# Two moves in a fused adaLN block: who loads the first key weights, and how the keys' square sums become a row

**Profiler page.** One profiled execution on the slowest core, in us unless ns is written; L12 is line 12 of the kernel. 1 busy time (PEld: TensorE's weight loads), 2 busy tenths in 40 slices (PEclk: granted clock), 3 DMA queues, 4 the chain that ended last, 5 costly groups with the idle time before them and its releaser, 6 DMA issues.

```text
span 210.1 us, 4098 instructions; the slowest of 8 cores (208.1 to 210.1 us)
## 1 busy us (share of the span) xinstructions
PE 202.9 (97%) x1336; PEld 182.7 (87%) x1336; DVE 159.0 (76%) x414; ACT 134.3 (64%) x315; POOL 0.9 (0%) x8
## 2 busy tenths in 40 slices
PE   6969999999999999999999999999999999999994
PEld 6858999999999999998888888888888888886964
DVE  1774875667786865998578987898897997886793
ACT  4131645455444455747798989988999889779540
POOL 1000000000000000000000000000000000000000
PEclk9997999999999999999999999999999999999999
DMA  5999598778889999938595779969989723323101
GB/s 111 285 308 308 194 345 253 232 203 271 204 169 221 363 303 271 355 57 286 202 263 171 152 112 369 312 144 317 263 118 250 281 63 90 101 58 111 36 0 50
DMA packets 17444, 43.08 MB, mean 205 GB/s; under 512 B 2192, under 2 KB 2704, under 8 KB 16784
## 3 DMA queue, kind: packets, MB, share of 16 engines
q1 hardware_dynamic: 15408, 36.00, 61.0%
q10 hardware_dynamic: 2016, 6.82, 9.3%
HBM read 42.55 MB, written 0.26 MB: 204 GB/s over the span
## 4 chain that ended last, share of the span: by engine, by line
PE 90%; DMA 4%; DVE 3%; SPq 1%; issue 1%; ACT 0%; DVEq 0%
PE bank L934 21%; PE bank L868 21%; PE bank L863 14%; PE bank L978 9%; PE bank L968 7%; PE bank L950 7%; DMA wv_raw<-wmod_early 4%; PE bank L958 3%; PE bank L887 2%; PE bank L1081 1%; PE bank L984 1%; PE bank L1003 1%; DVE early L557 1%; PE bank L859 1%; PE bank L1075 1%
## 5 line engine op out<-in xcount | busy, mean ns | idle before, releaser
L934 PE MATMUL bank<-w_hi,hcat 128*128 128x512 f32 x128 | 45.3, 435 | 0.1
L868 PE MATMUL bank<-hcat,w_hi 128*128 128x256 f32 x240 | 45.0, 288 | 0.0
L868 PEld LDWEIGHTS bank<-hcat,w_hi 128*128 128x128 f32 x240 | 37.2, 191 | 0.0
L868 PE MATMUL bank<-hcat,w_lo 128*128 128x256 f32 x120 | 33.9, 283 | 0.0
L863 PE MATMUL bank<-h,w_raw 128*128 128x128 f32 x256 | 31.3, 275 | 0.0
L863 PEld LDWEIGHTS bank<-h,w_raw 128*128 128x128 f32 x256 | 30.1, 192 | 0.1
L371 ACT ACTIVATE work<-kT 128x512 f32<-128x512 f32 x15 | 9.5, 632 | 30.3 <-DVE kT L603 30.3
L934 PEld LDWEIGHTS bank<-w_hi,hcat 128*128 128x128 f32 x128 | 23.8, 189 | 4.8 <-issue 0.4
L934 PE MATMUL bank<-w_lo,hcat 128*128 128x512 f32 x64 | 25.3, 395 | 0.0
L611 DVE TENSOR_SCALAR qT<-bank,vec,gain 128x128 f32<-128x128 f32 x32 | 11.7, 406 | 17.3 <-ACT work L364 15.8
L428 ACT ACTIVATE work<-work,negmax,rms 128x256 f32<-128x256 f32 x32 | 19.2, 599 | 5.9 <-DVE negmax L690 5.4
(11 more groups left out here) (145 smaller groups left out, 338.1 us busy)
## 6 DMA issues: line engine op xcount, KB each, us to landing
wv_raw<-wv SPq DMA_DIRECT2D x32, 256.0 KB, 7.0
wo_raw<-wo SPq DMA_DIRECT2D x32, 256.0 KB, 4.1
w_raw<-wk SPq DMA_DIRECT2D x13, 512.0 KB, 5.6
w_raw<-wq ACTq DMA_DIRECT2D x13, 512.0 KB, 7.2
w_raw<-wmod_late SPq DMA_DIRECT2D x4, 1024.0 KB, 7.6
w_raw<-wk SPq DMA_DIRECT2D x6, 256.0 KB, 11.3
w_raw<-wq SPq DMA_DIRECT2D x3, 512.0 KB, 12.3
wv_raw<-wmod_early SPq DMA_DIRECT2D x4, 256.0 KB, 7.8
```

The costliest lines, as they stand in the source:

```text
L868: last = mm(k_place(n), lhs[:, s, n % 2, k, :], hcat[:, k, rhs], start=k == 0 and i == 0, stop=k == KT - 1 and i == 2)
L934: last = mm(v_bank[t][:, :], hcat[:, k, lhs], rhs[:, s], start=k == 0 and i == 0, stop=k == KT - 1 and i == 2)
```

**Timings so far.**

| what | before |
|---|---|
| time, median of 3 runs | 211.39 us (210.98 to 211.99) |
| time of the profiled execution | 211.91 us |
| its span, slowest core | 210.1 us |
| spans of the eight cores | 208.1 to 210.1 us |
| TensorE (PE) busy | 202.9 us, 97% |
| VectorE (DVE) busy | 159.0 us, 76% |
| ScalarE (ACT) busy | 134.3 us, 64% |
| DMA, mean over the span | 205 GB/s |

**Computes.**

```python
mod = (_silu(L0_c) @ L0_wmod).reshape(L0_c.shape[0], 6, 1, -1)
sa, ca, ga, sb, cb, gb = (mod[:, 0], mod[:, 1], mod[:, 2], mod[:, 3], mod[:, 4], mod[:, 5])
...
h = _layernorm(x, axis=-1) * (1 + ca) + sa
# attention: 32 heads of 128; rms_norm runs over all 4096 columns of a token
q = h @ Wq + bq
k = h @ Wk + bk
v = h @ Wv + bv
q = rms_norm(q, gq)
k = rms_norm(k, gk)
...
attn = softmax((q @ k.T) * scale)      # per head
out = (attn @ v) @ Wo + bo
x = x + ga * out
# then a second layernorm with sb, cb and a linear layer with a LoRA term, gated by gb
```

**Change tried.** Five things change:

- The two 256 KB loads of the first key weights are issued by ScalarE, right after its square root for the first layernorm, no longer by SyncE between chunks 2 and 3.
- The first keys' matmuls on tile 0 of `h` come ahead of everything of chunk 2.
- Of chunk 2, row tiles 2 and 3 are done directly on TensorE, only 0 and 1 on VectorE (before, all four on VectorE).
- The 18 warm-up matmuls become 14, and 5 more behind the variance.
- The keys' square sums are taken as a row by one 128x256 matmul; its variance, root, reciprocal and Newton step are done on 128x256 tiles; the `diag` step and ScalarE's copy of `rk` go. The last queries' `gain_q` moves ahead of the reciprocal. `rms` now holds one column, and VectorE adds the two halves of the queries' sums first.

```diff
@@ -43,10 +43,10 @@
 PROBS = 3
 AHEAD = 3
 LEAD = 6
-WARM = 18
+WARM, WARM_NORM = 14, 5
 HALVED = (0, KT - 1)
 
-WEIGHED = (0, 2, KT, KT - 1)
+WEIGHED = (0, 2, 2, KT - 1)
 
 SA, CA, GA, SB, CB, GB = range(6)
 LATE = (GA, GB, SB, CB)
@@ -276,8 +277,6 @@
                 sp.dma_start(x_sb[:, t, :], x[t * P:(t + 1) * P, :]).then_inc(x_in[t], 16)
             for i in range(KT - 1):
                 load_mod1(i)
-            for n in range(2):
-                sp.dma_start(first_k[:, n], wk[0, :, n]).then_inc(head_in[0][n], 16)
             load_mod1(KT - 1)
             for i in range(1, 3):
                 load_stream(i)
@@ -336,6 +335,8 @@
             nc.scalar.activation(silu[:, 0], c_sb[:, :], ACT.Exp, scale=-1.0).then_inc(c_exp, 1)
             act.wait_ge(var_ready, 1)
             nc.scalar.activation(norm[:, 1], norm[:, 0], ACT.Sqrt).then_inc(root_ready, 1)
+            for n in range(2):
+                act.dma_start(first_k[:, n], wk[0, :, n]).then_inc(head_in[0][n], 16)
 
             def hi_w(p):
                 act.wait_ge(raw_in[SLOT["k", p]], LANDED["k", p])
@@ -409,8 +410,10 @@
                 square_k(p)
             square_q(PAIRS - 1)
             nc.scalar.activation(table[:, 1:2], ones[:, 0:1], ACT.Sqrt)
+            act.wait_ge(rk_var_ready, 1)
+            nc.scalar.activation(rk[:, :], rk_var[:, :], ACT.Sqrt).then_inc(rk_root, 1)
             act.wait_ge(rms_var, 1)
-            nc.scalar.activation(rms[:, 1], rms[:, 0], ACT.Sqrt).then_inc(rms_root, 1)
+            nc.scalar.activation(rms[:, 1, 0:1], rms[:, 0, 0:1], ACT.Sqrt).then_inc(rms_root, 1)
             nc.scalar.activation(table[:, 2:3], ones[:, 0:1], ACT.Exp)
             hi_wv(5)
             hi_wv(6)
@@ -453,8 +456,6 @@
                 nc.scalar.activation(prob[n % PROBS], prob[n % PROBS], ACT.Copy, scale=rowinv[:, n % 2:n % 2 + 1]).then_inc(prob_ready, 1)
 
             copy_v(0)
-            act.wait_ge(rk_mm, 1)
-            nc.scalar.activation(rk[:, :], rk_bank[:, 0:S], ACT.Copy).then_inc(rk_ready, 1)
             exp(0)
             exp(1)
             normalise(0)
@@ -581,8 +582,6 @@
             weigh1(2, 0)
             weigh1(2, 1)
             modulation1(1)
-            weigh1(2, 2)
-            weigh1(2, 3)
             split_h(0)
             modulation1(2)
             split_h(1)
@@ -662,19 +661,27 @@
             dve.wait_ge(k_summed, PAIRS - 1)
             nc.vector.tensor_tensor(acc_k[:, 0:S], acc_k[:, 0:S], acc_k[:, S:], ALU.add).then_inc(k_summed, 1)
             add_last_q(1)
+            dve.wait_ge(q_summed, NG + 1)
+            nc.vector.tensor_tensor(acc_q[:, 0:OWN], acc_q[:, 0:OWN], acc_q[:, OWN:S], ALU.add).then_inc(q_summed, 1)
             lo_wv(3)
 
+            dve.wait_ge(rk_mm, 1)
+            nc.vector.tensor_scalar(rk_var[:, :], rk_bank[:, 0:S], 1.0 / INNER, RMS_EPS, ALU.mult, ALU.add).then_inc(rk_var_ready, 1)
             dve.wait_ge(rms_mm, 1)
-            nc.vector.tensor_scalar(rms[:, 0], rms_bank[:, 0:(TT + 1) * P:P], 1.0 / INNER, RMS_EPS, ALU.mult, ALU.add).then_inc(rms_var, 1)
+            nc.vector.tensor_scalar(rms[:, 0, 0:1], rms_bank[:, 0:1], 1.0 / INNER, RMS_EPS, ALU.mult, ALU.add).then_inc(rms_var, 1)
+            gain_q(PAIRS - 1)
+            dve.wait_ge(rk_var_ready, 1)
+            dve.wait_ge(rk_root, 1)
+            link(nc.vector.reciprocal(rk[:, :], rk[:, :]))
+            link(nc.vector.tensor_tensor(rk_step, rk[:, :], rk[:, :], ALU.mult))
+            link(nc.vector.scalar_tensor_tensor(out=rk_step, in0=rk_step, scalar=-0.5, in1=rk_var[:, :], op0=ALU.mult, op1=ALU.mult))
+            nc.vector.scalar_tensor_tensor(out=rk[:, :], in0=rk_step, scalar=1.5, in1=rk[:, :], op0=ALU.add, op1=ALU.mult).then_inc(rk_ready, 1)
             dve.wait_ge(rms_var, 1)
             dve.wait_ge(rms_root, 1)
-            link(nc.vector.reciprocal(rms[:, 2], rms[:, 1]))
-            link(newton(rms[:, 2], rms[:, 0], rms[:, 3]))
-            for t in range(TT):
-                nc.vector.tensor_scalar(diag[:, t], ident[:], rms[:, 2, t:t + 1], None, ALU.mult).then_inc(diag_ready, 1)
-            nc.vector.tensor_scalar(rms[:, 4, 0:1], rms[:, 2, TT:TT + 1], SOFTMAX_SCALE, None, ALU.mult).then_inc(rms_ready, 1)
-            nc.vector.tensor_scalar(rms[:, 4, 1:2], rms[:, 2, TT:TT + 1], -SOFTMAX_SCALE, None, ALU.mult).then_inc(rms_ready, 1)
-            gain_q(PAIRS - 1)
+            link(nc.vector.reciprocal(rms[:, 2, 0:1], rms[:, 1, 0:1]))
+            link(newton(rms[:, 2, 0:1], rms[:, 0, 0:1], rms[:, 3, 0:1]))
+            for i, factor in enumerate((SOFTMAX_SCALE, -SOFTMAX_SCALE)):
+                nc.vector.tensor_scalar(rms[:, 4, i:i + 1], rms[:, 2, 0:1], factor, None, ALU.mult).then_inc(rms_ready, 1)
             lo_wv(4)
             lo_wv(5)
             dve.wait_ge(rms_ready, 2)
@@ -857,7 +864,7 @@
                 pe.wait_ge(mod1_weighed, sum(WEIGHED[1:i + 1]))
                 for m in range(2):
                     mm(mod1_place(i, m), mod1_acc[:, i - 1, m * P:(m + 1) * P], ones[:],
-                       start=WEIGHED[i] == KT, stop=True).then_inc(mod1_done[m], 1)
+                       start=False, stop=True).then_inc(mod1_done[m], 1)
 
             def queries(n, k):
                 return mm(q_place(n), raw_pair[:, SLOT["q", n // 2], n % 2, k, :], h[:, k, 0:OWN], start=k == 0, stop=k == KT - 1)
@@ -870,6 +877,9 @@
 
             pe.wait_ge(const_ready, 3)
             for i in range(WARM):
+                mm(bank[4][:, 0:P], ones[:], ident[:], start=True, stop=True)
+            pe.wait_ge(var_ready, 1)
+            for i in range(WARM_NORM):
                 mm(bank[4][:, 0:P], ones[:], ident[:], start=True, stop=True)
             pe.wait_ge(silu_ready, 1)
             columns(0, range(KT // 2))
@@ -889,8 +899,11 @@
 
             columns(1, range(WEIGHED[1], KT))
             sum1(1)
+            for n in range(2):
+                first_keys(n, range(1))
+            columns(2, range(WEIGHED[2], KT))
             sum1(2)
-            for tiles in (range(2), range(2, 3)):
+            for tiles in (range(1, 2), range(2, 3)):
                 for n in range(2):
                     first_keys(n, tiles)
             columns(3, range(WEIGHED[3], KT))
@@ -1022,22 +1035,15 @@
                 last.then_inc(mod2_mm, 1)
                 mm(gate2_bank[:, :], ones[:], mod_acc[:, L_GB], start=True, stop=True).then_inc(gate2_mm, 1)
 
-            def sum_squares(i, blocks):
-
-                for j, block in enumerate(blocks):
-                    last = mm(rms_bank[:, i * P:(i + 1) * P], block, ones[:], start=j == 0, stop=j == len(blocks) - 1)
-                return last
-
             pe.wait_ge(q_ready, H - 2)
             for c in range(2):
                 pe.wait_ge(wv_lo, c + 1)
                 values_of(c, 0)
             pe.wait_ge(k_ready, H)
             pe.wait_ge(k_summed, PAIRS)
-            for t in range(TT):
-                sum_squares(t, [acc_k[:, t * P:(t + 1) * P]])
-            pe.wait_ge(q_summed, NG + 1)
-            sum_squares(TT, [acc_q[:, j * OWN:(j + 1) * OWN] for j in range(2)]).then_inc(rms_mm, 1)
+            mm(rk_bank[:, 0:S], ones[:], acc_k[:, 0:S], start=True, stop=True).then_inc(rk_mm, 1)
+            pe.wait_ge(q_summed, NG + 2)
+            mm(rms_bank[:, 0:P], acc_q[:, 0:OWN], ones[:], start=True, stop=True).then_inc(rms_mm, 1)
             for c in range(2, KT):
                 pe.wait_ge(wv_lo, c + 1)
                 last = values_of(c, 0)
@@ -1045,10 +1051,6 @@
             scores(0)
             scores(1)
             values_of(0, 1).then_inc(v_mm, 1)
-            for t in range(TT):
-                pe.wait_ge(diag_ready, t + 1)
-                last = mm(rk_bank[:, t * P:(t + 1) * P], ones[:], diag[:, t], start=True, stop=True)
-            last.then_inc(rk_mm, 1)
             for c in range(1, KT):
                 values_of(c, 1).then_inc(v_mm, 1)
             scores(2)
```

More of the change, by code:

```diff
@@ L114, in adaln_block @@
         norm = sb("norm", [P, 4, TT])
-        rms = sb("rms", [P, 5, TT + 1])
-        diag = sb("diag", [P, TT, P])
+        rms = sb("rms", [P, 5, 2])
+        rk_var = sb("rk_var", [P, S])
         rowmax = sb("rowmax", [P, 2])
@@ L141, in adaln_block @@
         acc_k, acc_q = early[:, 2 * D:3 * D], early[:, 3 * D:4 * D]
+        rk_step = early[:, 0:S]
         mod_acc = early[:, :].rearrange("p (m d) -> p m d", m=4)
@@ L188, in adaln_block @@
         rms_mm, rms_var, rms_root, rms_ready = sem("rms_mm"), sem("rms_var"), sem("rms_root"), sem("rms_ready")
-        diag_ready, rk_mm, rk_ready = sem("diag_ready"), sem("rk_mm"), sem("rk_ready")
+        rk_mm, rk_var_ready, rk_root, rk_ready = sem("rk_mm"), sem("rk_var_ready"), sem("rk_root"), sem("rk_ready")
         wv_hi, wv_lo, v_first_mm, v_mm, v_copied, v_copied_dve = (
```

**Outcome.** Run time went up by 3.7%.

The kernel after takes 219.24 us (median of four runs, 218.37 to 220.09); the kernel before, run beside it, 211.51 us. The ratio is 1.0373, 95% interval 1.0328 to 1.0418: slower by 7.7 us.

A forecast was written before the change was run, and what follows sets the result against it. TensorE was taken to bound the kernel nearly everywhere, so its idle and half-clock times count. Start -2.4, middle delay +2.35 and half clock +1.2 sum to +1.2 us: 212.5 us, range 209.6 to 214.4 us.

The forecast's parts named there:

- -2.4 us at the start: Start: tile 0 and direct chunk 2 matmuls fill TensorE's 2.06 us hole, clock holds, third chunk's sum ends 2.4 us sooner.
- +3.55 us in the middle: Between projections and attention: +2.35 us from VectorE's longer chain plus +1.2 us for the half clock.
- I count no new wait: Start: key weights come by a second queue, bytes ahead of chunk 2 stay the same, so no wait is added.
- The reciprocal was put at 1.9 us: Middle, VectorE: 256 elements per partition take 1.9 us, estimated at 7 ns per element from 164 and 178 ns.
- the case in which it takes 0.42 us: Middle: reciprocal at usual VectorE pace, idle near 1.4 us, clock holds, middle costs 0.95 us, kernel about 209.9; no separate chance.
- The first maximum was to begin 3.2 us later: Middle, VectorE: first maximum moves from 98.89 to near 102.1 us, releasing the scores of head 2 near 102.6 us.
- the idle time, put at 2.8 us: Middle: TensorE, ready at 99.7 us, idles about 2.8 us before the scores of head 2.
- The delay without the clock: Middle: scores of head 2 start near 102.6 us in place of 100.25 us, +2.35 us.
- the clock was put at 1.2 us more: Middle: the idle brings the half clock again, up to +1.8 us, of which two thirds, 1.2 us, were counted.

**Why the prediction was wrong.**

Forecast were 212.5 us with a range of 209.6 to 214.4 us; measured were 219.24 us against 211.51 us. The direction was right, but the loss of 7.7 us is far more than the 1.2 us forecast. The sum had two parts, -2.4 us at the start and +3.55 us in the middle. The middle came out near its forecast, partly by luck; the start was wrong by its sign.

**The main cause of the slowdown** is a pair of stalls of TensorE, each followed by a stretch at the half clock on a part of the cores. At the start it waits for the first key weights, 2.7 to 4.3 us on every core, since ScalarE now issues their loads only after its square root: with the start of the change alone the kernel is slower by 4.5 us (ratio 1.0212), and with the same start but the loads given back to SyncE by 0.1 us (1.0005). In the middle it waits 1.7 us on every core for VectorE's chain with the wide reciprocal. With the middle alone the kernel is slower by 3.1 us (1.0147, but the interval of 0.9983 to 1.0312 does not exclude no change), and with the reciprocal left out of that by 0.4 us (1.0019, 0.9983 to 1.0056). The traces decide here: with the reciprocal, from the first value matmul to the first transpose of attention takes 12.9 us, or 14.4 to 14.5 us where the clock falls; without it 11.1 us on all eight cores; in the kernel before 11.0 us.

**The step that failed: "I count no new wait" for the key loads, since the bytes ahead of chunk 2 stay the same.** It looked at chunk 2, which indeed came no later (VectorE took it up at 11.92 us, before at 12.19 us). It never asked when the key weights themselves land. The two loads, before (SyncE) and after (ScalarE), one view of each kernel, issue times in us, then issue to landing:

```profile
L280 SPq DMA_DIRECT2D w_raw<-wk x2: 441/658/874, 3.5 to 4.0; - x2
...
DMA to landing us min/median/max: 9.5/9.6/9.7
```

```profile
L339 ACTq DMA_DIRECT2D w_raw<-wk x2: 335/409/483, 6.9 to 7.3; - x2
...
DMA to landing us min/median/max: 8.5/9.3/10.1
```

Before, they landed between 13.0 and 13.7 us. That was hidden, since nothing asked for them ahead of 14.78 us. After, they are issued 3.4 us later and land at about 15.5 and 17.4 us, while the change asks for them at 12.3 us. The old landing times were in the trace before, and showed that even an unchanged issue would leave tile 0 to wait in a hole that begins at 12.2 us: with the loads back on SyncE, TensorE still waits 0.5 to 1.2 us for them.

**A separate queue does not overtake the backlog.** The keys' loads meet transfers that SyncE has issued before them, or within some 3 us after, and that are not yet done. DMA view of core 4 after, for three windows (packets, MB, share of the 16 engines' time; q1 is SyncE's queue, q10 ScalarE's), from 9 to 12 us:

```profile
q1 hardware_dynamic: 332, 0.85, 78.4%
q10 hardware_dynamic: 70, 0.14, 24.2%
```

from 12 to 15 us:

```profile
q1 hardware_dynamic: 175, 0.47, 57.8%
q10 hardware_dynamic: 154, 0.28, 30.5%
```

and from 15 to 17.5 us, when for most of the time one of the two loads is left:

```profile
q1 hardware_dynamic: 375, 0.74, 87.9%
q10 hardware_dynamic: 64, 0.10, 11.0%
```

So the 512 KB took 10.5 us from the first issue to the last landing. In SyncE's own queue they had taken about as long, 10.2 us: the second queue was no slower, it only began 3.4 us later. The Trainium skill, "DMA: Bandwidth & Descriptors", section "Queues, rings and completion order", says that each DMA engine takes turns between the queues it has work for, packet by packet. The trace agrees that both queues progress together; their shares are not equal, 30.5% against 57.8% from 12 to 15 us. When the same loads are issued at 1.2 us on ScalarE's queue they land by 11.5 us and no matmul waits for them, so the late issue is what hurts and not the queue; but then the second half of x takes 6.9 us in place of 3.4 us, and the kernel is still slower by 1.0 us (1.0049).

**The order made it worse.** TensorE runs its program in order, so the tile 0 matmuls that wait for weights hold chunk 2 back, and with it the next tiles of `h` and chunk 3. TensorE of core 4 after:

```profile
15.50 1.22 PE L897 MATMUL bank<-h,w_raw 128*128 128x256 f32 x2 [3.15 <-DMA w_raw<-wk]
17.45 1.22 PE L897 MATMUL bank<-h,w_raw 128*128 128x256 f32 x2 [0.72 <-DMA w_raw<-wk]
18.46 1.92 PE L857 MATMUL bank<-silu,wv_raw 128*128 128x128 f32 x8
```

L857 is chunk 2. VectorE was done with its half of it at 12.8 us; TensorE begins at 18.46 us. With the late loads alone, in the order of before, the kernel was slower by 2.9 us (1.0138), and streamed keys (the pairs that follow these first ones) began 2.5 us later in the median core; with the new order, the direct half of chunk 2 and the moved warm-up as well it was 4.5 us and 6.5 us.

**The gain of 2.4 us was read from one core.** Most of it was the half clock after the idle 2.06 us. The twelve matmul instructions of the first keys that follow the hole, on core 7 and on core 0 before, one view of each:

```profile
14.78 4.44 PE L887 MATMUL bank<-h,w_raw 128*128 128x256 f32 x12
```

```profile
14.41 2.75 PE L887 MATMUL bank<-h,w_raw 128*128 128x256 f32 x12
```

That is 1.7 of the 2.4 us. But core 7 is the only one before whose clock fell there in earnest (mean granted clock 0.991, the others 0.999 to 1.000). Core 0 waits 1.7 us at the same place and keeps the full clock; its windows in the kernel before:

```profile
12.20:14.26 2.06, 0.37 (x4) 0.40 (x4) 1.97 (x7) 0.56 (x1) 0.00 (x0) 1.00 1.03 365
...
17.00:18.00 1.00, 1.00 (x10) 0.99 (x9) 0.56 (x3) 0.00 (x0) 0.00 (x0) 1.00 1.02 362
```

With full clocks nearly everywhere, little is left to win: even with the loads back on SyncE, the new start begins the streamed keys at 21.7 us in the median core, against 20.5 us before. Instead of giving the clock back, the change took it away: cores 5 and 7 keep the full clock at the start and begin to stream near 23.8 us, the six others lose it and begin at 25.3 to 27.1 us. So some 3.3 us of a median core's delay come without any lower clock, and up to 3.3 us more with it.

**The middle was right in mechanism, and its total close because two misses cancel.** The reciprocal was put at 1.9 us, worked out from one and three elements for each partition, and took 1.74 us; the case in which it takes 0.42 us did not come. The Trainium skill, "VectorE: DVE Perf Modes", section "Walkthrough: the 8-slice pipeline in each mode", says that the reciprocal is an iterative divide with a repeat count of 8. The trace agrees in that it takes longer for each element: 1.74 us against 0.42 us for the plain multiplication of the same 128x256 tile that follows it. The first maximum was to begin 3.2 us later against the first value matmul and began 2.05 us later, so the idle time, put at 2.8 us, is 1.7 plus 0.3 us. The delay without the clock was put at 2.35 us and is 1.9 us, on the five cores that kept the full clock; the clock was put at 1.2 us more and is 1.5 us, on the three whose clock fell. Their 3.4 us stand against 3.55 us forecast.

**What to carry to other kernels.**

Before a consumer is moved ahead, read when its data lands now, not only when it is used: slack that nobody uses hides the landing. A load moved to another engine is issued when that engine's program reaches it, shares the DMA engines with every queue already filled, and an earlier place takes its time from whoever was first. Read a gain that rests on a fallen clock on all cores, and keep wide reciprocals off a chain that an in-order TensorE waits for: take them while the value is a narrow column.

**What was not expected of the hardware.**

- The same wait does not always cost the clock. In the change all eight cores wait 1.7 us in the middle, and the clock falls on three. With the middle of the change alone, core 0 and core 5 both idle 1.7 us at the same instruction; from first value matmul to first transpose core 0 takes 12.9 us and core 5 14.5 us, at 1.2 GHz for part of it. What tells them apart was not found.
- Beside a filled queue of SyncE, ScalarE's queue got 24.2%, then 30.5% of the DMA engines' time, and 11.0% for its last load, not half.
- 512 KB issued on ScalarE's queue at 1.2 us doubled the time that the second half of x took to land, from 3.4 to 6.9 us on the core looked at; on all eight cores the slower load of x took 6.1 to 6.9 us, before 3.0 to 4.1 us.
